# In the causal softmax, ScalarE instead of VectorE scales V by the reciprocal of the sums

## What was changed

The multiplication of V by the reciprocal leaves VectorE's list and stands in ScalarE's list, as an Identity activation with a scale for each partition, behind exponential n + 1 and ahead of the copy of a transposed group. The reciprocal itself stays on VectorE behind maximum n + 1. `RC` is 4, and `NCS` is 18.

```diff
@@ VectorE: def c_scale_v(n)
                 dve.wait_ge(s("c_exp"), n + 1)
                 dve.reciprocal(inv, den).then_inc(s("c_inv"), 1)
                 dve.wait_ge(s("c_inv"), n + 1)
-                if n >= RC:
-                    dve.wait_ge(s("c_pv"), n - RC + 1 + 2 * (CSTEP[n - RC][1] == J - 1))
-                dve.wait_ge(s("c_v"), 2 * (b + 1))
-                dve.tensor_scalar(vs[n % RC], vc[:, b * J + j, :], inv, None, ALU.mult)\
-                   .then_inc(s("c_vs"), 1)
@@ ScalarE
+            def c_scale_v(n):
+
+                b, j = CSTEP[n]
+                act.wait_ge(s("c_inv"), n + 1)
+                if n >= RC:
+                    act.wait_ge(s("c_pv"), n - RC + 1 + 2 * (CSTEP[n - RC][1] == J - 1))
+                act.wait_ge(s("c_v"), 2 * (b + 1))
+                act.activation(vs[n % RC], vc[:, b * J + j, :], ACT.Identity, scale=small[:, 4 + n % 2:5 + n % 2]).then_inc(s("c_vs"), 1)
+
             for n, (b, j) in enumerate(CSTEP):
...
                 act.activation(pc[n % RC][:, 0:w], ps[:, o:o + w], ACT.Exp, bias=small[:, n % 2:n % 2 + 1],
                                accum_out=small[:, 2 + n % 2:3 + n % 2]).then_inc(s("c_exp"), 1)
+                if n >= 1:
+                    c_scale_v(n - 1)
                 if 1 <= n < 4:
                     copy_group(act, "c", 2 + n)
...
+            c_scale_v(NCS - 1)
             transposes_act(act, "d", 0)
```

## The computation

```python
def _L0_attn_ref(x, Wq, Wk, Wv):
    q = x @ Wq.T
    k = x @ Wk.T
    v = x @ Wv.T
    mask = jnp.triu(jnp.ones((n, n), dtype=x.dtype), k=1)
    s = (jnp.einsum('bnd,bmd->bnm', q, k) - (1.0 - mask) * 10000000000.0) * scale
    s = jax.nn.softmax(s, axis=1)          # over the queries
    return jnp.einsum('bnm,bmd->bnd', s, v)
...
h = h + _L0_attn_ref(_layernorm(h, axis=-1), L0_attn_Wq, L0_attn_Wk, L0_attn_Wv)
h = h + _L0_ffn_ref(_layernorm(h, axis=-1), ...)
```

## Where the time went without the edit

| what | value |
|---|---|
| median of three runs | 518.77 us (516.98 to 520.9) |
| profiled execution: its own time, its span | 518.24 us, 516.1 us |
| PE busy | 467.1 us, 91% of the span |
| DVE busy | 215.4 us, 42% |
| ACT busy | 240.2 us, 47% |
| the stage of the change | about 78 to 122 us from the span's start |
| PE busy in 78 to 92, 92 to 106 and 106 to 122 us | 12.46, 12.27 and 12.26 us |
| DVE busy in the same stretches | 8.79, 9.59 and 12.82 us |
| ACT busy in the same stretches | 7.46, 5.82 and 6.52 us |
| granted TensorE clock in the same stretches | 1.00, 1.00 and 0.91 |

### Profiler output for the unedited kernel

The page is one execution under the profiler, slowest core; times in us unless marked ns, Lnnn a source line. Parts: engine busy times, 40 slices in busy tenths (PEclk is TensorE's granted clock), DMA queues, the critical chain, the costliest instruction groups (busy, mean ns, idle before and its releaser), DMA issues.

```text
span 516.1 us, 15320 instructions
## 1 busy us (share of the span) xinstructions
PE 467.1 (91%) x6748; PEld 269.1 (52%) x6748; DVE 215.4 (42%) x443; ACT 240.2 (47%) x346; POOL 53.7 (10%) x49
## 2 busy tenths in 40 slices
PE   4999848896795999999999999999999999999952
PEld 2744636675684555565454455545555455545522
DVE  6666565785556432212242223323232324231546
ACT  3100125443323455565656566655665565556510
POOL 1000040010202000001300130013001300130031
PEclk9799869998997899999999999999999999999965
DMA  8943333200001000000000000000000000000000
GB/s 299 295 147 102 103 93 103 65 4 3 1 4 45 1 3 1 1 3 1 1 3 9 3 1 3 9 1 1 3 10 1 2 3 10 3 1 1 11 0 9
DMA packets 14655, 17.55 MB, mean 34 GB/s; under 512 B 4016, under 2 KB 12608, under 8 KB 14528
## 3 DMA queue, kind: packets, MB, share of 16 engines
q1 hardware_dynamic: 14528, 16.59, 10.8%
q0 software_dynamic: 64, 0.00, 0.0%
HBM read 16.00 MB, written 0.59 MB: 32 GB/s over the span
## 4 chain that ended last, share of the span: by engine, by line
PE 75%; issue 9%; DVE 8%; POOL 3%; ACT 1%; DMA 1%; POOLq 1%; SPq 0%; DVEq 0%
PE ps L796 25%; PE ps L815 24%; PE ps L526 3%; PE ps L359 2%; PE ps L360 2%; POOL stat L320 2%; PE ps L768 2%; PE ps L612 2%; PE ps L759 1%; PE ps L434 1%; PE ps L657 1%; PE ps L722 1%; DVE xs L397 1%; DMA plain<-w_plain 1%; PE ps L861 1%
## 5 line engine op out<-in xcount | busy, mean ns | idle before, releaser
L1432 ACT ACTIVATE big<-ps 128x768 f32<-128x768 f32 x216 | 175.1, 811 | 125.1 <-PE ps L796 123.9
L796 PE MATMUL ps<-big,x_t 64*64 64x384 f32 x1728 | 179.6, 485 | 0.2 <-DVE mid L1189 0.2
L815 PE MATMUL ps<-big,mid 64*64 64x384 f32 x1728 | 178.4, 482 | 0.0
L815 PEld LDWEIGHTS ps<-big,mid 64*64 64x64 f32 x1728 | 67.4, 133 | 72.0 <-issue 66.1
L796 PEld LDWEIGHTS ps<-big,x_t 64*64 64x64 f32 x1728 | 63.9, 133 | 53.3 <-issue 48.0
L320 POOL TENSOR_TENSOR stat<-stat 128x3 f32<-128x3 f32 (+2 forms) x13 | 16.3, 1257 | 404.4 <-DVE stat L390 404.4
L1183 DVE COPY big<-ps 128x384 f32<-128x384 f32 x24 | 13.4, 558 | 93.6 <-PE ps L759 93.6
L353 POOL TENSOR_TENSOR big<-small,big 128x24 f32<-128x24 f32 x6 | 25.0, 4167 | 33.3 <-DVE big L1242 33.3
L1391 ACT ACTIVATE mid<-ps,small 128x1152 f32<-128x1152 f32 (+7 forms) x18 | 16.0, 890 | 18.8 <-DVE small L1120 16.5
L657 PE MATMUL ps<-mid 64*64 64x64 f32 x816 | 18.5, 227 | 4.2 <-DVE mid L1099 3.8
L434 PE MATMUL ps<-plain,xs 128*128 128x128 f32 x54 | 11.0, 356 | 12.4 <-DVE xs L397 9.1
(11 more groups left out here) (156 smaller groups left out, 473.4 us busy)
## 6 DMA issues: line engine op xcount, KB each, us to landing
big<-w_route SPq DMA_DIRECT2D x64, 128.0 KB, 2.1
mid<-gamma_t SPq DMA_DIRECT2D x8, 512.0 KB, 8.6
raw<-x_stack SPq DMA_DIRECT2D x4, 256.0 KB, 4.3
big<-w_factors SPq DMA_DIRECT2D x1, 832.0 KB, 15.7
out<-raw SPq DMA_DIRECT2D x6, 96.0 KB, 1.8
plain<-w_plain SPq DMA_DIRECT2D x1, 521.5 KB, 6.1
big<-w_stack SPq DMA_DIRECT2D x1, 292.0 KB, 3.0
big<-w_late SPq DMA_DIRECT2D x1, 256.0 KB, 3.3
```

The costliest lines, as they stand in the source:

```text
L796: m = pe.matmul(ps[k * D:(k + 1) * D, o:o + CH], x, g_ring[u % GR][hd * D:(hd + 1) * D, :], start=True, stop=True)
L815: m = pe.matmul(ps[hd * D:(hd + 1) * D, o:o + CH], v, pe_ring[r * D:(r + 1) * D, n % RING, hd, :], start=first, stop=last, skip_group_chec ...
L1432: act.activation(pe_ring[:, n % RING, :, :], ps[:, o:o + 2 * BANK].rearrange("p (h t) -> p h t", h=2)[:, :, 0:CH], ACT.Tanh, scale=0.5 * f ...
```

## Expected

TensorE's products with V were taken to bound the stage's first half, VectorE with the layer norm its second. Losses of 2.8 + 3.2 less 1.0 us made 5.0 us, so 523.8 us, between 519.8 and 527.0.

## On the chip

Change in run time: +0.98%.

The changed kernel took 521.83 us, the median of 18 runs, and the kernel before, run beside it, 518.02 us. The ratio is 1.0098 with a 95% interval of 1.0066 to 1.0129: about 1% slower. This ratio leaves out, as slow, the six of the 18 runs of the kernel before that lay over 1.5% above its fastest, while the two medians over all runs are 3.8 us (0.7%) apart; it is slower either way. The profiled execution has a span of 520.7 us, against 516.1.

The account below looks back on a forecast made before the run.

Parts of the forecast that it names:

- The first half: Stage's first half, where TensorE ends last: V ready only behind exponential n + 1 delays products 0, 2 and 3, 2.8 us lost.
- The change of sequences: Where the stage's sequences change: V coming behind the next exponential was estimated to lose 0.7 us.
- The wide steps: Second half's wide steps: maximum, exponential, scaling, product and next scores become one loop, estimated to lose 1.8 us.
- VectorE gives back 1.0: Second half: 0.25 us a step off VectorE, about four steps ahead of the layer norm's end, takes 1.0 us off.
- The last steps: Last steps of the stage's second half: the later V was estimated to lose 0.7 us.
- The other side: Whole stage: only product 0's 0.65 us is lost, nine second-sequence scalings save 2.25 us, about 517.2 us; no separate chance given.

## Afterwards

### Why the prediction came out as it did

The change made the kernel 1.0% slower (ratio 1.0098, 1.0066 to 1.0129), and the main cause is the order. A step's scaled V, which VectorE gave about 0.4 us behind the next maximum, came only when ScalarE had also done the next exponential and read its sums. TensorE's waits for V grew from 3.8 us in three waits to 8.9 us in eight (and 0.57 in a ninth). The added work on ScalarE is not the cause: with the same 18 operations of 0.34 us at the same places, but V still from VectorE, the kernel took 0.9985 (0.995 to 1.0021) of before. Nor is the engine: with the first eight scalings on ScalarE ahead of the next exponential the ratio was 1.0 (0.9966 to 1.0034), and behind it 1.0051 (1.0013 to 1.0089). These two intervals overlap; in the traces the stage took 43.05 and 45.64 us, and TensorE's gaps of 1.11, 0.57 and 0.68 us are in the second alone. With only the first eight scalings held back on VectorE until the next exponential, and none on ScalarE, the same three gaps came (1.22, 0.69 and 0.90 us). For the other ten scalings, with 1.5 us of the loss behind maximum 9, the place is shown in traces alone: from maximum 9 to the next layer's transposes it took 20.93 us before, 22.44 with the change and 21.19 with all 18 scalings on ScalarE ahead of the exponentials.

The prediction was 523.8 us, 5.0 us over the 518.77 us it started from. Measured were 521.83 us, and 518.02 us for the kernel before in more runs. These medians are 3.8 us apart, the ratio makes 5.1 us of it, and the two traces 4.84 us in this stage. The result lies inside the forecast range, and at the border between "within 1%" and "slower by over 1%", which had equal chances. The mechanism held; that the sum came so near the traces' 4.84 us is in part luck, for its terms missed by 0.5 us one way and 0.7 us the other. Term by term:

- *The first half loses 2.8 us: 0.65 at product 0, 1.15 at product 2, 1.0 at product 3.* Measured 3.33 us (0.71 up to maximum 3, 2.62 from there to maximum 9). Product 0 came 0.67 us later, product 2 1.33 us more and product 3 0.81 us more (it began at 92.90 instead of 90.09 us, 2.81 in all, as summed). The forecast's own times for product 2, V at 89.4 and a start at 88.11, make 1.29 us and not 1.15. As a whole that part held. The sum stopped one step too early: exponential 5 reuses a buffer that product 3 reads, so it waits for product 3 (1.60 us in the changed trace, 1.01 us before), and V of step 4 now stood behind it. In ScalarE's timeline of the kernel before that wait is there too, but no V behind it:

  ```profile
  91.61 0.79 ACT L1391 ACTIVATE mid<-ps,small 128x640 f32<-128x640 f32 x1 [1.01 <-PE ps L657]
  ```

  TensorE then idled 0.68 us ahead of product 4. With scaling 4 alone ahead of exponential 5 that gap went and this stretch fell from 16.49 to 15.93 us. The miss was that only two of the things an exponential waits for were followed, the copy and the maximum, and not the buffer.
- *The change of sequences costs 0.7 us.* Measured 0.46 us. Product 8 waits 1.74 us instead of 0.45, but the scores behind it had waited 0.52 us for exponential 9 before, and that wait is gone.
- *The wide steps cost 1.8 us, and VectorE gives back 1.0.* The net 0.8 us was forecast, and 0.45 measured (13.48 - 13.03). Both terms were about twice too large, and their errors cancel in part. The 0.25 us is the duration of one scaling, but VectorE's next instruction started 0.16 us after the scaling's start. Its timeline before:

  ```profile
  108.26 0.15 DVE L1094 RECIPROCAL small<-small 128x1 f32<-128x1 f32 x1
  108.45 0.25 DVE L1099 TENSOR_SCALAR mid<-mid,small 128x64 f32<-128x64 f32 x1
  108.61 0.75 DVE L381 SCALAR_TENSOR_TENSOR tmp<-stat,raw 128x576 f32<-128x576 f32 x1
  ```

  and with the change:

  ```profile
  111.93 0.15 DVE L1094 RECIPROCAL small<-small 128x1 f32<-128x1 f32 x1
  112.12 0.76 DVE L381 SCALAR_TENSOR_TENSOR tmp<-stat,raw 128x576 f32<-128x576 f32 x1
  113.87 0.96 DVE L1115 TENSOR_REDUCE small<-ps 128x1 f32<-128x768 f32 x1 [0.99 <-PE ps L618]
  ```

  From the reciprocal to the norm's step it took 0.35 us before and 0.19 with the change. Maximum 11 to 12, maximum 13 to 14, and maximum 14 to the norm's last step ahead of GpSimd's part each became 0.15 to 0.18 us shorter, 0.49 in all. Against that, maximum 12 to 13 became 0.92 us longer, for VectorE now waited 0.99 us for TensorE's scores, which it had not done there before. It also waited 0.26 us ahead of maximum 15, but behind that it waits for GpSimd's part of the norm in both kernels, so this wait cost nothing.
- *The last steps cost 0.7 us.* Measured 0.60 us.
- *The other side, 517.2 us: the waits hide in slack and VectorE's relief comes off in full.* It did not happen with the scaling behind the exponential. With all scalings ahead of it, VectorE's stretch from maximum 11 to maximum 16 did become shorter, 12.60 us instead of 13.03, but each exponential started about 0.3 us later behind its maximum, and the kernel still took 1.0066 (1.0024 to 1.0108). That run was expected between 0.998 and 1.003, and only part of its excess is accounted for: in its trace maximum 3 to the transposes is 1.47 us longer than before, 0.77 of it in a gap for which the profile shows no wait, and another 2.1 us lie between maximum 0 and maximum 3, where TensorE ran at half clock in that execution.

The changed kernel's scaling starts 0.09 us after the start of the read of the sums, with no table load between exponential and scaling. The Trainium skill (ScalarE: Activation LUTs, "Table sets: the hidden batching unit") says that cheap functions such as identity appear in every set; the trace agrees.

### What to carry to other kernels

An operation moved to another engine takes the place that it has in that engine's list: all that stands ahead of it, and all that those instructions wait for (a copy that waits for transposes, an exponential that waits for a ring buffer), is now ahead of its consumer. So price the place before the duration; here the added 18 operations cost nothing that was measured (0.9985, 0.995 to 1.0021), and the place behind the exponential made the stage 4.84 us longer in the trace. A place ahead of the exponential is not free either, since the exponential then starts later; with all 18 there the kernel was still 0.7% slower (1.0024 to 1.0108). The Trainium skill (Perfetto Trace Analysis, "Optimizing Scalar/DVE Operations") says that offloading from VectorE to ScalarE may make sense if VectorE is saturated; here VectorE was busy 8.79 of the first 14 us of the stage, and it was nowhere on the chain of waits there but for the first maximum.

### What the runs showed of the hardware

TensorE's granted clock just ahead of the change differs from one profiled execution to the next. The windows 72 to 79 and 79 to 85 us (us; busy us and instructions of each engine; granted clock; DMA share; GB/s), first in the kernel before:

```profile
72.00:79.00 7.00, 6.24 (x80) 3.88 (x79) 3.19 (x7) 1.85 (x5) 0.87 (x1) 0.79 0.35 100
79.00:85.00 6.00, 4.46 (x108) 2.95 (x106) 3.57 (x7) 4.00 (x7) 0.00 (x0) 1.00 0.36 104
```

and in the kernel with the added wait on VectorE:

```profile
72.00:79.00 7.00, 5.96 (x36) 2.79 (x38) 2.65 (x3) 2.07 (x4) 0.00 (x0) 0.50 0.29 94
79.00:85.00 6.00, 5.51 (x86) 3.35 (x82) 1.36 (x4) 2.40 (x5) 0.00 (x0) 0.50 0.31 92
```

A clock of 0.50 is 1.2 of the 2.4 GHz. It was 0.50 in the first window in three of the runs' traces (the added wait, all scalings ahead, scaling 4 alone ahead), 0.74 or 0.79 in four, and 1.00 in the one with the first eight behind; all eight had the low clock in some part of 62 to 72 us, before the first scaling. TensorE had idled 6.2 to 8.6 us shortly before, somewhere between 57 and 71 us, in every kernel, and its clock rose again while it worked. Maximum 0 to maximum 3 then took 9.69 us in the kernel with all scalings ahead, against 7.59 before, though it has no gap ahead of product 0. The Trainium skill (TensorE: Matmul & The Clock Gate, "Part 1") says that the number of matmuls that run at the low clock at a kernel's start varies from run to run of one kernel. These traces are from the middle of a kernel, one execution each of eight kernels that are alike up to the first scaling; as far as that goes, they agree. Four of the ten executions of the kernel with all scalings ahead had a mean clock of 0.931, and none of the 25 beside it of the kernel before was under 0.937; whether the order of the scalings has a part in that was not tried and stays open.
